# One wide bias load, x centred while scaled, W_v raw, x^T of batch 0 in halves, a new order at batch borders, and W_gate and W_down rounded on GpSimd

## The edit

- The host lays bk, bq and bo, repeated for all 128 partitions, into the array of constants, and one load brings them with the decay; bv comes with the identity and the mask. Before, three broadcasts and a strided load brought the four.
- x is scaled and centred in one operation (shift1 = -mean * rstd), so W_v is used as it is: its column mean and its centring are gone. For batch 1 GpSimd does this operation, for the others ScalarE.
- x^T of batch 0 comes in two halves; the first products of k and q go by halves of the contraction. The mean of W_q is computed behind the first products of k.
- At the end of a batch, the transposition of the next y2 comes before down tile 6, and the last down tile follows the first up and gate products of the next batch. For hidden tile 0 both high products come before both low ones.
- GpSimd rounds W_gate and W_down (VectorE did), and the order on ScalarE, VectorE and GpSimd changes with all this; decayed_bk is made by ScalarE, the sum of |W_down| stands before norm 2 of batch 0, fewer keep_warm products are run, and low parts of y and the sum x + bo go tile by tile.

```diff
...
@@ -45 +51,4 @@
-    c[:, C_DECAY:C_EPS] = decay.reshape(T, P).T
+    c[:, C_DECAY:C_BK] = decay.reshape(T, P).T
+    c[:, C_BK:C_BQ] = bk
+    c[:, C_BQ:C_BO] = bq
+    c[:, C_BO:C_EPS] = bo
@@ -50 +59,2 @@
-    c[:, C_MASK:] = head[:, None] == head[None, :]
+    c[:, C_MASK:C_BV] = head[:, None] == head[None, :]
+    c[:, C_BV:] = bv.reshape(DH, P).T
...
@@ -241 +252 @@
-            return gate_ps[h] if b == 0 else (bank_a, bank_b)[h]
+            return ((up_ps[1], gate_ps[1]) if b == 0 else (bank_a, bank_b))[h]
...
@@ -266,4 +277 @@
-            sp.dma_start(cst[:, 0:C_IDENT], const[:, 0:C_IDENT]).then_inc(decay_in, 16)
-            sp.dma_start(bk_all[:], bk.partition_broadcast(P)).then_inc(bk_in, 16)
-            sp.dma_start(bq_all[:], bq.partition_broadcast(P)).then_inc(bq_in, 16)
-            sp.dma_start(bo_all[:], bo.partition_broadcast(P)).then_inc(bo_in, 16)
+            sp.dma_start(cst[:, 0:C_IDENT], shared[:, 0:C_IDENT]).then_inc(bias_in, 16)
@@ -271 +279 @@
-            sp.dma_start(wv_c[:], wv.rearrange("(h p) d -> p h d", p=P)).then_inc(wv_in, 16)
+            sp.dma_start(wvT[:], wv.rearrange("(h p) d -> p h d", p=P)).then_inc(wv_in, 16)
@@ -273,3 +281 @@
-            sp.dma_start(cst[:, C_IDENT:], const[:, C_IDENT:]).then_inc(ident_in, 16)
-            sp.dma_start(bv_col[:], bv.rearrange("(h p) -> p h", p=P), allow_slow_non_contiguous=True).then_inc(bv_in, 16)
-            load_xt(1)
+            sp.dma_start(cst[:, C_IDENT:], shared[:, C_IDENT:]).then_inc(ident_in, 16)
@@ -276,0 +283 @@
+            load_xt(1)
@@ -317,2 +324 @@
-                for j in range(2):
-                    t = part(j, 2)
+                for t in range(T):
@@ -322,2 +328,6 @@
-                nc.gpsimd.tensor_tensor(xb[:], rows(x_all, b), bo_all[:].unsqueeze(1).broadcast_to([P, T, D]),
-                                        ALU.add).then_inc(s_xb, 1)
+                for t in range(T):
+                    nc.gpsimd.tensor_tensor(xb[:, t], rows(x_all, b)[:, t], bo_all, ALU.add).then_inc(s_xb, 1)
+            def round_weight(n, raw):
+                pool.wait_ge(inv_done, n + 1)
+                nc.gpsimd.tensor_scalar(flat(raw[:]), flat(raw[:]), inv_scale[:, n:n + 1], MAGIC, ALU.mult, ALU.add).then_inc(w_rounded, 1)
@@ -330,4 +339,0 @@
-            def round_up_weight():
-                pool.wait_ge(inv_done, 1)
-                nc.gpsimd.tensor_scalar(flat(wu_raw[:]), flat(wu_raw[:]), inv_scale[:, 0:1], MAGIC, ALU.mult, ALU.add).then_inc(up_rounded, 1)
@@ -335 +340,0 @@
-            rstd1_of(0)
@@ -337 +342,4 @@
-            pool.wait_ge(bo_in, 16)
+            rstd1_of(0)
+            pool.wait_ge(bias_in, 16)
+            for j in range(2):
+                pool.wait_ge(x0_in[j], 16)
@@ -340 +348,2 @@
-            round_up_weight()
+            round_weight(0, wu_raw)
+            round_weight(1, wg_raw)
...
@@ -343,0 +354,5 @@
+            pool.wait_ge(s_shift1, 2)
+            for t in range(T):
+                last = nc.gpsimd.tensor_scalar(y[:, t], rows(x_all, 1)[:, t], rstd1[:, 1, t:t + 1], shift1[:, t:t + 1],
+                                               ALU.mult, ALU.add)
+            last.then_inc(s_y, 1)
@@ -347,0 +363,2 @@
+                if b == 0:
+                    low_of_y(a)
@@ -349 +366,2 @@
-                low_of_y(a)
+                if b:
+                    low_of_y(a)
...
@@ -378 +396 @@
-                    act.wait_ge(s_y_lo, b * 2)
+                    act.wait_ge(s_y_lo, b * T)
@@ -380 +398,2 @@
-                    last = nc.scalar.activation(y[:, t], rows(x_all, b)[:, t], ACT.Copy, scale=rstd1[:, b % 2, t:t + 1])
+                    last = nc.scalar.activation(y[:, t], rows(x_all, b)[:, t], ACT.Identity, scale=rstd1[:, b % 2, t:t + 1],
+                                                bias=shift1[:, t:t + 1])
...
@@ -452 +468,2 @@
-            act.dma_start(xt_raw[:, 0], xt[0].rearrange("(h p) n -> p h n", p=P)).then_inc(xt_in[0], 16)
+            for h in range(DH):
+                act.dma_start(xt_raw[:, 0, h], xt[0, part(h, P)]).then_inc(xt0_in[h], 16)
...
@@ -458,0 +477,6 @@
+            act.wait_ge(xt0_in[1], 16)
+            nc.scalar.copy(xT_hi[:, 0, 1], xt_raw[:, 0, 1]).then_inc(s_xT_hi, 1)
+            act.wait_ge(bias_in, 16)
+            for t in range(T):
+                last = nc.scalar.activation(decayed_bk[:, t], bk_all, ACT.Copy, scale=decay[:, t:t + 1])
+            last.then_inc(bk_decayed, 1)
@@ -465 +488,0 @@
-            sum_abs(0, wu_raw)
@@ -467 +490 @@
-            sum_abs(1, wg_raw)
+            sum_abs(0, wu_raw)
@@ -469 +492 @@
-            high_of_xT(1)
+            sum_abs(1, wg_raw)
@@ -471,0 +495 @@
+            high_of_xT(1)
@@ -474,0 +499 @@
+            sum_abs(2, wd_raw)
@@ -477 +501,0 @@
-            sum_abs(2, wd_raw)
@@ -479,2 +502,0 @@
-            act.wait_ge(x_in[0], 16)
-            scaled_x(1)
@@ -481,0 +504 @@
+            ternary(2, qdT, wd_raw)
@@ -486 +508,0 @@
-            ternary(2, qdT, wd_raw)
@@ -512 +533,0 @@
-                    act.wait_ge(x_in[a], 16)
@@ -516 +536,0 @@
-                norm2(a)
@@ -517,0 +538 @@
+                norm2(a)
@@ -549,0 +571,3 @@
+                if b:
+                    dve.wait_ge(s_y, b)
+                nc.vector.scalar_tensor_tensor(shift1[:], mv1[:, :, 0], -1.0, rstd1[:, b % 2], ALU.mult, ALU.mult).then_inc(s_shift1, 1)
...
@@ -576,0 +605,2 @@
+            def normalise_q_rest(b):
@@ -606 +635,0 @@
-                dve.wait_ge(s_xb, b + 1)
...
@@ -678,3 +707,0 @@
-            def round_weight(n, raw):
-                nc.vector.tensor_scalar(flat(raw[:]), flat(raw[:]), inv_scale[:, n:n + 1], MAGIC, ALU.mult, ALU.add).then_inc(w_rounded, 1)
@@ -688,4 +715,2 @@
-            for j in range(2):
-                dve.wait_ge(x0_in[j], 16)
-                norm1_stats(0, range(2 * j, 2 * j + 2))
-            norm1_var(0)
+            dve.wait_ge(x0_in[0], 16)
+            norm1_stats(0, range(0, 2))
@@ -693,0 +719,4 @@
+            dve.wait_ge(x0_in[1], 16)
+            norm1_stats(0, range(2, 4))
+            norm1_var(0)
+            low_of_weight(wk_lo, wk_c, wk_hi, wk_hi_done, wk_lo_done)
@@ -696,2 +725 @@
-            low_of_weight(wk_lo, wk_c, wk_hi, wk_hi_done, wk_lo_done)
-            dve.wait_ge(decay_in, 16)
+            dve.wait_ge(bias_in, 16)
@@ -699,4 +726,0 @@
-            dve.wait_ge(bk_in, 16)
-            for t in range(T):
-                last = nc.vector.tensor_scalar(decayed_bk[:, t], bk_all[:], decay[:, t:t + 1], None, ALU.mult)
-            last.then_inc(bk_decayed, 1)
@@ -705 +728,0 @@
-            low_of_weight(wq_lo, wq_c, wq_hi, wq_hi_done, wq_lo_done)
@@ -706,0 +730 @@
+            low_of_weight(wq_lo, wq_c, wq_hi, wq_hi_done, wq_lo_done)
@@ -710 +733,0 @@
-            dve.wait_ge(bq_in, 16)
@@ -716,2 +739 @@
-            dve.wait_ge(v_mean, 1)
-            centre(wv_c, down_ps[1][:, D:2 * D], v_centred)
+            normalise_q_sums(0)
@@ -719,3 +741 @@
-            nc.vector.tensor_scalar(up_scale[:], scale[:, 0:1], 1.0 / ACT_SCALE, None, ALU.mult).then_inc(up_scaled, 1)
-            nc.vector.tensor_scalar(hid_scale[:], inv_scale[:, 0:1], HID_SCALE / ACT_SCALE, None, ALU.mult)
-            normalise_q(0)
+            normalise_q_rest(0)
@@ -723 +742,0 @@
-            dve.wait_ge(bv_in, 16)
@@ -728 +747,3 @@
-            round_weight(1, wg_raw)
+            nc.vector.tensor_scalar(up_scale[:], scale[:, 0:1], 1.0 / ACT_SCALE, None, ALU.mult).then_inc(up_scaled, 1)
+            nc.vector.tensor_scalar(hid_scale[:], inv_scale[:, 0:1], HID_SCALE / ACT_SCALE, None, ALU.mult)
+            chained(nc.vector.tensor_tensor(ug_scale[:], scale[:, 0:1], scale[:, 1:2], ALU.mult))
@@ -731,2 +751,0 @@
-            chained(nc.vector.tensor_tensor(ug_scale[:], scale[:, 0:1], scale[:, 1:2], ALU.mult))
-            norm2(0)
@@ -734 +753,4 @@
-            norm1_stats(1)
+            norm1_stats(1, range(0, 2))
+            norm2(0)
+            scale_of(2)
+            norm1_stats(1, range(2, 4))
@@ -741,2 +762,0 @@
-            scale_of(2)
-            round_weight(2, wd_raw)
@@ -751,0 +772 @@
+                    finish(b - 1)
@@ -766,0 +788,2 @@
+                if a < LAST:
+                    norm1_decay(a + 1)
@@ -776,2 +798,0 @@
-                if a < LAST:
-                    norm1_decay(a + 1)
@@ -780,2 +801,3 @@
-                finish(b)
-            for e in range(E - 1):
+            hidden(0, LAST)
+            finish(LAST - 1)
+            for e in range(1, E - 1):
@@ -809,5 +831,5 @@
-                for t in range(T):
-                    if not first and t >= 2:
-                        pe.wait_ge(s_k, t - 1)
-                    for d in range(DH):
-                        pe.wait_ge(s_xT_hi, d + 1)
+                for d in range(DH):
+                    pe.wait_ge(s_xT_hi, d + 1)
+                    for t in range(T):
+                        if not first and t >= 2:
+                            pe.wait_ge(s_k, t - 1)
@@ -814,0 +837,3 @@
```

(181 more changed lines are left out.)

13 lines of the change are left out of this document (4 added, 9 removed).

## The program it belongs to

```python
x = x + attention(layernorm(x))      # y = layernorm(x), per batch
#   Q = relu(y Wq^T + bq) * decay;  K = relu(y Wk^T + bk) * decay;  V = y Wv^T + bv
#   KV = sum_n K V^T per head;  Z = 1 / (Q . sum_n K + 1e-6)
#   attention = ((Q KV) * Z) Wo^T + bo          decay = exp(-pos / 512)
x = x + ffn(layernorm(x))
#   wu, wg, wd = ternary(W_up), ternary(W_gate), ternary(W_down)
#   scale = mean(|W|) + 1e-8;  ternary(W) = clip(round(W / scale), -1, 1) * scale
#   ffn = (silu(y2 wu^T) * (y2 wg^T)) wd^T      hidden width 1024
```

## Baseline

| | before |
|---|---|
| time, median of 3 | 186.5 us (186.31 to 186.54) |
| profiled execution, its time | 183.61 us |
| its span | 181.8 us |
| PE busy | 163.1 us (90%), 1087 products |
| DVE busy | 124.5 us (68%) |
| ACT busy | 93.1 us (51%) |
| POOL busy | 77.2 us (42%) |
| granted TensorE clock | 1.0 of full speed in every slice |

### Profiler output for the unedited kernel

The page is one execution under the profiler, slowest core; times in us unless marked ns, Lnnn a source line. Parts: engine busy times, 40 slices in busy tenths (PEclk is TensorE's granted clock), DMA queues, the critical chain, the costliest instruction groups (busy, mean ns, idle before and its releaser), DMA issues. The chain is left out here.

```text
span 181.8 us, 2852 instructions
## 1 busy us (share of the span) xinstructions
PE 163.1 (90%) x1087; PEld 119.3 (66%) x1087; DVE 124.5 (68%) x256; ACT 93.1 (51%) x154; POOL 77.2 (42%) x66
## 2 busy tenths in 40 slices
PE   7599787979979999969999999699999999699991
PEld 2378654943767677648896685588777677355571
DVE  0589897976999748466789567467598585543263
ACT  3348634749943466637234674555334615455540
POOL 2349692022286279022671495221902641245400
PEclk9999999999999999999999999999999999999999
DMA  4999997000000000003000000030000000030003
GB/s 158 249 178 402 352 358 272 5 0 4 0 2 0 0 4 0 0 4 115 0 2 0 0 5 0 0 119 0 0 0 4 0 0 0 0 119 0 2 2 115
DMA packets 9022, 11.23 MB, mean 62 GB/s; under 512 B 816, under 2 KB 7472, under 8 KB 9008
## 3 DMA queue, kind: packets, MB, share of 16 engines
q1 hardware_dynamic: 8192, 10.00, 18.0%
q10 hardware_dynamic: 816, 1.05, 1.6%
HBM read 8.95 MB, written 2.10 MB: 61 GB/s over the span
## 5 line engine op out<-in xcount | busy, mean ns | idle before, releaser
L328 POOL TENSOR_TENSOR hid_lo<-hid,hid_hi 128x512 f16<-128x512 f32 x27 | 32.5, 1205 | 69.8 <-ACT hid_hi L435 69.8
L645 DVE SCALAR_TENSOR_TENSOR hid<-silu,hid_scale,gate 128x512 f32<-128x512 f32 x31 | 23.1, 746 | 21.0 <-PE gate L940 10.5
L946 PE MATMUL down<-qdT,hid_hi 128*128 128x256 f16 x128 | 29.5, 273 | 4.7 <-POOL hid_lo L328 4.7
L435 ACT CAST hid_hi<-hid 128x512 f16<-128x512 f32 x31 | 19.2, 618 | 26.9 <-DVE hid L645 26.9
L429 ACT ACTIVATE silu<-up,up_scale 128x512 f32<-128x512 f32 x32 | 21.9, 684 | 19.7 <-PE up L940 19.6
L947 PE MATMUL down<-qdT,hid_lo 128*128 128x256 f16 x128 | 29.4, 273 | 0.0
L936 PE MATMUL up<-y2T_hi,quT 128*128 128x512 f16 x64 | 19.3, 380 | 0.6 <-ACT y2T_hi L425 0.6
L940 PE MATMUL up<-y2T_lo,quT 128*128 128x512 f16 x64 | 19.2, 379 | 0.2 <-DVE y2T_lo L635 0.2
L936 PE MATMUL gate<-y2T_hi,qgT 128*128 128x512 f16 x64 | 19.0, 379 | 0.0
L940 PE MATMUL gate<-y2T_lo,qgT 128*128 128x512 f16 x64 | 19.0, 379 | 0.0
L946 PEld LDWEIGHTS down<-qdT,hid_hi 128*128 128x128 f16 x128 | 12.5, 98 | 8.6 <-POOL hid_lo L328 5.4
(11 more groups left out here) (226 smaller groups left out, 374.9 us busy)
## 6 DMA issues: line engine op xcount, KB each, us to landing
xt_raw<-in_xt_dram SPq DMA_DIRECT2D x3, 512.0 KB, 10.0
x_all<-in_x_dram SPq DMA_DIRECT2D x3, 512.0 KB, 10.2
out_dram<-x_all SPq DMA_DIRECT2D x3, 512.0 KB, 2.9
wu_raw<-in_w_up_dram SPq DMA_DIRECT2D x1, 1024.0 KB, 12.4
wg_raw<-in_w_gate_dram SPq DMA_DIRECT2D x1, 1024.0 KB, 14.7
wd_raw<-in_w_down_dram SPq DMA_DIRECT2D x1, 1024.0 KB, 12.6
x_all<-in_x_dram SPq DMA_DIRECT2D x2, 256.0 KB, 4.4
xt_raw<-in_xt_dram ACTq DMA_DIRECT2D x1, 512.0 KB, 5.8
```

The lines of the kernel that those rows point to most:

```text
L328: nc.gpsimd.tensor_tensor(hid_lo[:, i], hid[:, i], hid_hi[:, i], ALU.subtract).then_inc(s_hid_lo, 1)
L435: nc.scalar.copy(hid_hi[:, e % HID_BUFS], hid[:, e % HID_BUFS]).then_inc(s_hid_hi, 1)
L645: nc.vector.scalar_tensor_tensor(hid[:, e % HID_BUFS], silu[:, e % 2], hid_scale[:], gate_ps[e % 2][:], ALU.mult, ALU.mult).then_inc(s_hid, 1)
L946: mm(ps, hid_hi[:, e % HID_BUFS, tok], qdT[:, e], start=e == 0 and t % 2 == 0, stop=False, skip_group_check=True)
```

## Expected

The prediction took the dependent chain of the first 45 us and the three batch borders as the bounds: 186.5 - 2.6 (start) - 3.7 (borders) = 180.2 us, range 178.3 to 183.2.

## Timing with the edit

Run time went down by 3.2%.

The changed kernel takes 178.92 us (178.29 to 179.91, 5 runs) against 186.31 us (185.68 to 186.54, 5 runs) for the kernel before: ratio 0.968, 95% interval 0.9623 to 0.9738. The quotient of these two medians is 0.960, outside that interval, and no run shows what makes up the difference. In two later sets of runs the kernel before had medians of 184.91 and 185.24 us; against those, 178.92 us gives 0.968 and 0.966. So the gain is 7.4 us by this comparison and 6.0 to 6.3 us against the later medians. The profiled execution after took 179.91 us, with a span of 178.1 us. It is the slowest of the five, and its mean granted clock, 0.981, is the lowest of the five (the others have 0.988 to 1.0).

What follows compares the result with a forecast made beforehand.

Steps and rivals of the forecast that it cites:

- the start: First 45 us: one wide bias load brings W_q and all behind 3 us sooner; about 4 us lead, 2.6 us kept.
- the borders: Three batch borders: next batch's up and gate products replace TensorE's 4.7 us of waits, less 0.3 us each; gain 3.7 us.
- The give-back: First 45 us: GpSimd rounding (3.06 us against 1.28) before batch 1's rstd and W_down sum before norm 2 cost some lead.
- The rival: GpSimd's order holds batch 1's rstd and centred x behind two roundings; start gains nothing, about 187.5 us; chance of slower 0.05.

## Looking back

### Why the total came out near the forecast, and the start did not

**The main cause of the measured gain is the new order at the three batch borders.** Before, TensorE stopped at each border for 1.6 us, 4.7 us in all, until GpSimd had the low part of the last hidden tile. With this order alone put into the kernel before, the waits went and the time fell from 184.91 to 180.81 us (ratio 0.9773, interval 0.9749 to 0.9797). With it taken out of the changed kernel, 4.5 us of the waits came back, and the time was 184.24 us, against 185.24 us for the kernel before on the same chip (ratio 0.9949, interval 0.992 to 0.9978). The two parts multiply to 0.9723, inside the interval of the whole (0.9623 to 0.9738). In us, by the ratios, they are 4.2 and 0.9, 5.1 together. The changed kernel's 178.92 us lies 6.0 to 6.3 us under the two later medians of the kernel before and 7.4 us under the 186.31 us of its own comparison. What is left, 0.9 to 1.2 us by the later medians and 2.3 us by its own, has no cause shown; the kernel before differed by 1.1 to 1.4 us between the sets.

**The prediction was 180.2 us from a start worth 2.6 us and borders worth 3.7 us.** The total lies 1.3 us from the measured 178.92 us, and that it lies so near is partly luck. The start was 1.7 us too large, the borders 0.5 to 1.2 us too small, and these errors offset each other in part.

**The borders: right mechanism, term too small.** I had the next batch's up and gate products wait 0.3 us for the transposed y2 at each border. They waited for nothing. At the end of batch 0, ScalarE's high part of the second half ran from 77.71 to 78.30 us, behind down tile 6 and the first high product, and VectorE's low part from 78.45 to 79.13 us, behind the high products. By the traces the stretch from the moment at which TensorE folds W_o for batch 1 to the end shrank from 118.3 to 113.4 us, 4.9 us instead of 3.7; by the ratio of the border order alone it was 4.2 us.

**The start: the step that failed.** I forecast that the wide bias load would bring W_q and all behind it 3 us sooner, the first k tile at 11.3 us, and 2.6 us of gain in the end. The slow stretch did vanish (from 53 to 77 GB/s to 386 to 393 GB/s between 8.1 and 11.5 us). But W_q had never stood behind the broadcasts: it comes through the other queue, and in the kernel before TensorE's wait for it ended at 8.64 us, while the slow stretch ran from 8.1 to 11.5 us. At most half a microsecond of W_q's transfer lay in the slow stretch, so there were no 3 us to win for it. What the freed bandwidth did change is that the W_up load of 1 MB, next behind the biases in its queue, now moved beside W_q. W_q took 9.2 us to land instead of 6.8, TensorE waited for it at 9.84 to 11.50 us, and the first k tile left at 14.57 us, 3.3 us later than forecast and 1.5 us later than before. The second norm's rstd, forecast near 33 us, began at 36.51 us (37.05 before).

In the trace of the changed kernel, the slowest of its five executions, the granted clock also fell during that wait from 1.00 (2.4 GHz) to 0.50 (1.2 GHz) and was back only after 16 us; products that followed took up to nearly twice their time. This comes on top and not in every execution: two of the five have a mean clock of 1.0, and a kernel with the same start and a wait of 1.57 us for W_q kept it at 1.00. There the first k tile left at 13.97 us, still later than the 13.03 us before.

Two runs show the part of the late W_q. The wide load alone made the kernel before slower (186.66 us, ratio 1.0081). The changed kernel with W_up held back until W_q was in landed W_q in 6.9 us, kept the clock at 1.00 and took 177.4 us (ratio 0.9584 against 0.968, about 1.8 us; 1.5 us by the medians). The Trainium skill, page "DMA: Bandwidth & Descriptors", section "Queues, rings and completion order", says that each DMA engine takes turns between the queues that have work for it, packet by packet. By that rule a load's landing depends on what the other queue holds, and these landings agree. If the parts of the start add up, the wide load's loss of 1.5 us and the 0.9 us that the start gained as a whole leave about 2.4 us for the rest of it (an estimate; the pieces of that rest were not tried one by one).

**The give-back: named, but under-priced.** I had warned that the rounding of W_down on GpSimd stands before batch 1's rstd, and had taken 3.06 us for a rounding. It took 2.0 us; the 3.06 us had been measured while VectorE multiplied two SBUF tiles beside it, which may be the reason but was not tried apart. What I had not seen is VectorE's side: it now waits for the scale of W_down before it finishes batch 1's statistics and the low parts of y2, and TensorE stood 1.47 us for those. With that scale taken behind the low parts of y2 and that rounding behind batch 1's rstd, the stretch from the second norm's rstd to batch 1's projection of q took 7.7 us instead of 9.75 and the kernel 177.0 us (ratio 0.9559, about 2.2 us below the changed kernel's 0.968). The gains of 1.8 and 2.2 us were not tried together, so how much of the start's missing 1.7 us (2.6 forecast, 0.9 measured) each makes up is open; either alone is of that size.

**The baseline hid an error.** The profiled execution before took 183.61 us, against a median of 186.31 us in the comparison. I subtracted differences read from it from the median as if it were a usual execution. A second trace of the same kernel (185.15 us, near its median of 185.2 us) has its projection of q for batch 1 at 46.88 us instead of 45.34, at clock 0.999. There GpSimd's 1024-element sum of x and bias began 0.4 us ahead of VectorE's subtraction for W_q and the subtraction took 2.51 us instead of 0.68. The changed kernel has this projection at 46.26 us. Against the second trace that is 0.6 us ahead; against the first, from which I forecast, it is 0.9 us behind. In the changed kernel's trace the sum goes in four pieces that end at 14.1 us, and the subtraction, at 15.72 us, took 0.68 us. That the pieces alone would have this effect was not tried.

**The rival**, a time near 187.5 us because GpSimd's order eats the start's gain and spoils later low parts, did not come true in the time, but half of its mechanism did: the order on GpSimd and VectorE cost the start about 2 us. Later low parts were never late; from 44 us on TensorE has no wait for a low part of a hidden tile or of y2 in the changed kernel.

### What to carry to other kernels

When a slow transfer is removed, ask which transfer inherits its bandwidth; it may be a large one that nobody needs yet, and the load that heads the chain then lands later, so hold the large one back behind it. At a boundary between stages, put products whose operands are ready between the last producer and its consumer, and check that the filler is itself covered. Before adding up differences from one trace, compare that execution's own time with the median, and where the two differ, compare a second trace and look for the instruction whose duration changed.

### What the runs showed of the hardware

- VectorE and GpSimd, each reading SBUF operands, can hold each other up for most of an instruction: in the kernel before, VectorE's 512-element subtraction took 0.68 us when it began 0.14 us before GpSimd's 1024-element sum, and 2.51 us when it began 0.4 us after it. GpSimd's sum took 2.80 and 2.38 us. Which one came first changed from execution to execution of the same kernel.
- A wait of TensorE can cost more than itself, and not each time. In the changed kernel's trace, after 1.7 us with almost no product (9.80 to 11.50 us, granted clock 0.78 over it), the clock stood at 0.50 from 11.5 to 16 us, and the four float32 products of a column mean took 2.08 us instead of 1.13. With the same start, a wait of 1.57 us and no fall, they took 1.13 us; in the kernel before, a wait of 2.22 us left the clock at 1.00. What decides between the two is open.
- While three loads that repeat 1 KB of memory for 128 partitions were served, all queues together moved 53 to 77 GB/s. With one load of the same contents laid out in full (418 KB, decay included) in their place, and a 1 MB load behind it, they moved 386 to 393 GB/s in the same stretch.
